# Four walks get a separate second one-hot tile and bank, and casts ahead of the first walk change place

### What is the reference?

```python
h = relu(layernorm(x)); x = x + L0(h)      # hyperbolic: rows scaled per node
    support = segment_sum(xt[src], dst)    # walk l0
h = relu(layernorm(x)); x = x + L1(h)      # attention, then 25 LIF steps: walks g1, ga, gb
h = relu(layernorm(x)); x = x + L2(h)      # by edge type, both directions: walks l2, l2b
h = relu(layernorm(x)); x = x + L3(h)      # two weighted convolutions: walks l3a, l3b
    out = segment_sum(h[src] * norm, dst)
```

### What does the change do?

Second blocks of l0, l2, l3a and l3b are built in EQ and summed in a bank of their own, ahead of the addition of the first block (as gb had it; `apart` is now every walk whose one-hots are in OH, and `halved` is what gb alone keeps). Ahead of walk l0: `edge_rows` and `chunk_ends` move into steps of `norm_groups`, the four column copies move from VectorE to ScalarE, the integer casts and the chunk table (`source_blocks`) move behind the row table, and ACC is zeroed by ScalarE in place of GpSimd.

```diff
+        SECOND_SUMS = {"l0": PS[:, 2880:3072], "gb": bank(2), "l2": bank(6), "l3a": bank(6), "l3b": bank(6)}
@@ gpsimd
-            pool.wait_ge(s_pair, 1)
-            pool.wait_ge(s_wt, 3)
-            pool.memset(ACC[:, :], 0.0).then_inc(s_zero, 1)
@@ tensor: aggregate
+                apart = onehots_ is OH
...
-                                sums(lambda t: rows(u, t), wk.more_onehot, before + w, 0, EQ, 2).then_inc(wk.more_sums, 1)
+                                sums(lambda t: rows(u, t), wk.more_onehot, before + w, 0, EQ, SECOND_SUMS[name]).then_inc(wk.more_sums, 1)
@@ scalar
             for req in requests["norms"]:
                 answer(*req)
+            act.wait_ge(s_cols, 1)
+            for k, column in enumerate((SRCF, DSTF, KEYF, WF)):
+                last = nc.scalar.activation(
+                    column[:, :].rearrange("p (b f) -> p b f", b=2),
+                    PS[:, 1024 * k:1024 * (k + 1)].rearrange("p (b f) -> p b f", b=2)[:, :, 0:4 * RP], ACT.Copy)
+            last.then_inc(s_wc, 1)
...
             nc.scalar.activation(WL2[:, NT4 * D:(NT4 + 1) * D], PS[:, 2048:2048 + D], ACT.Copy).then_inc(s_wc, 1)
+            act.wait_ge(s_pair, 1)
+            nc.scalar.activation(ACC[:, :], ONE[:, :].to_broadcast([P, NB * XW]), ACT.Copy, scale=0.0).then_inc(s_zero, 1)
             for req in requests["log"]:
                 answer(*req)
@@ vector
-            def edge_columns():
...
-                step(v.tensor_copy(cols(SRCF), columns(0)))
-                step(v.tensor_copy(cols(DSTF), columns(1)))
-                step(v.tensor_copy(cols(KEYF), columns(2)))
-                step(v.tensor_copy(cols(WF), columns(3)))
-                dve.sem_inc(s_wc, 1)
-
-            def source_blocks():
-
+            def source_rows():
+                dve.wait_ge(s_const, 9)
+                dve.wait_ge(s_wc, 1)
                 step(v.tensor_copy(SRCI[:, :], SRCF[:, :]))
                 dve.sem_inc(walks["l0"].free, RING)
+
+            def source_blocks():
+
                 step(v.tensor_copy(BLOCK_OF.bitcast(I32), SRCF[:, :]))
@@ vector: chunks
-                        if not apart:
+                        if joins:
                             with others(u % sets):
                                 with dve.Fori(0, more) as w:
...
@@ vector: ahead of walk l0
-            norm_groups("l0", X3, arrivals=X_PARTS, squares=5)
-            post()
-            edge_rows()
-            answered()
+            norm_groups("l0", X3, arrivals=X_PARTS, squares=5, between={NG + 2: edge_rows, NG + 3: chunk_ends})
+            ask()
...
-            chunk_ends()
...
             post()
-            edge_columns()
...
             post()
-            source_blocks()
+            source_rows()
             answered()
...
                 dve.sem_inc(s_tab, 1)
 
+            source_blocks()
             dve.wait_ge(s_in, 16 * N_LOADS)
```

More of the change, by code:

```diff
@@ L741, in sums, with aggregate @@
                         halfway()
-                    last = mm(bank(p if into is None else into)[:, 0:r.shape[1]], onehot(p, t, 1, onehots_), r, start=(t == 0), stop=(t == CT - 1))
+                    last = mm((bank(p) if into is None else into)[:, 0:r.shape[1]], onehot(p, t, 1, onehots_), r, start=(t == 0), stop=(t == CT - 1))
                 return last
-            def aggregate(name, rows_ready, rows, table=RANGES, parts=((NIT, None, None),), sets=1, onehots_=OH, apart=False):
+            def aggregate(name, rows_ready, rows, table=RANGES, parts=((NIT, None, None),), sets=1, onehots_=OH, halved=False):
                 wk = walks[name]
                 emptied = wk.added if onehots_ is OH else wk.joined
+                apart = onehots_ is OH
                 def chunk(i, u, beside):
@@ L757, in chunk @@
                     sums(lambda t: rows(u, t), wk.onehot, c + wk.turn * NCH, u % 2, onehots_,
-                         halfway=apart and (lambda: hold(pe, ot_ready, c + (NCH + 2)))).then_inc(wk.sums, 1)
+                         halfway=halved and (lambda: hold(pe, ot_ready, c + (NCH + 2)))).then_inc(wk.sums, 1)
                     with others(u % sets):
@@ L849, in _ @@
             aggregate("gb", lambda i, u: hold(pe, v_made, RING * i + (u + 1 + RING)),
-                      lambda u, t: VX[:, u * CT + t, :], apart=True)
+                      lambda u, t: VX[:, u * CT + t, :], halved=True)
             def typed_beside(g, t):
@@ L1225, in chunk_ends @@
                 dve.sem_inc(s_pair, 1)
-            def edge_columns():
[L1229 to L1233, removed]
-                dve.wait_ge(s_const, 9)
-                dve.wait_ge(s_cols, 1)
-                step(v.tensor_copy(cols(SRCF), columns(0)))
-                step(v.tensor_copy(cols(DSTF), columns(1)))
-                step(v.tensor_copy(cols(KEYF), columns(2)))
-                step(v.tensor_copy(cols(WF), columns(3)))
-                dve.sem_inc(s_wc, 1)
-            def source_blocks():
+            def source_rows():
+                dve.wait_ge(s_const, 9)
+                dve.wait_ge(s_wc, 1)
                 step(v.tensor_copy(SRCI[:, :], SRCF[:, :]))
                 dve.sem_inc(walks["l0"].free, RING)
+            def source_blocks():
                 step(v.tensor_copy(BLOCK_OF.bitcast(I32), SRCF[:, :]))
@@ L1261, in split, with norm_groups @@
                 tt(parts[2], scratch, parts[1], ALU.subtract)
-            def norm_groups(name, source, arrivals=(), squares=None):
+            def norm_groups(name, source, arrivals=(), squares=None, between={}):
                 k = norms[name]
@@ L1293, in norm_groups @@
                 for s in range(NG + parts[-1][1]):
+                    if s in between:
+                        between[s]()
                     for part, late in parts:
@@ L1354, in onehots @@
                 for t in range(CT):
-                    last = v.tensor_scalar(onehot(p, t), IOTA[:, bass.ds(b * P, P)], DSTF[:, bass.ds(c * CT + t, 1)],
+                    last = v.tensor_scalar(onehot(p, t, 1, of), IOTA[:, bass.ds(b * P, P)], DSTF[:, bass.ds(c * CT + t, 1)],
                                            weights[:, bass.ds(c * CT + t, 1)], ALU.is_equal, ALU.mult)
@@ L1364, in aggregate, with add @@
             def aggregate(name, result, F, weights=None, ahead=None, table=RANGES,
-                          parts=((NIT - 1, None, None),), sets=2, joins=False, apart=False, fold=None):
+                          parts=((NIT - 1, None, None),), sets=2, joins=False, halved=False, fold=None):
                 wk = walks[name]
                 of = OHB if joins else OH
-                n_first = CT // 2 if apart else CT
-                def add(b, p):
+                n_first = CT // 2 if halved else CT
+                apart = not joins
+                def add(b, source):
                     dest = result(b)
-                    return v.tensor_tensor(dest, dest, bank(p)[:, 0:F], ALU.add)
+                    return v.tensor_tensor(dest, dest, source[:, 0:F], ALU.add)
                 def join(p, k):
@@ L1389, in second_blocks @@
                             hold(dve, wk.more_sums, before + w + 1)
-                            add(b, 2).then_inc(wk.more_added, 1)
+                            add(b, SECOND_SUMS[name]).then_inc(wk.more_added, 1)
                         hold_here(dve, wk.more_added, before + more + 1)
@@ L1414, in chunks @@
                             fold_at(i, u)
-                        (add_joined(first, p) if joins else add(first, p)).then_inc(wk.added, 1)
-                        if not apart:
+                        (add_joined(first, p) if joins else add(first, bank(p))).then_inc(wk.added, 1)
+                        if joins:
                             with others(u % sets):
@@ L1421, in chunks @@
                                     hold(dve, wk.more_sums, before + w + 1)
[L1422 to L1426, removed]
+                                    hold(dve, wk.more_added, before + w + 1)
+                                    join(p, 2).then_inc(wk.more_joined, 1)
+                                    hold(dve, wk.more_joined, before + w + 1)
+                                    add_joined(b, 2).then_inc(wk.more_added, 1)
                         dve.nop(nofuse=True).then_inc(wk.free, 1)
@@ L1793, in _ @@
             weigh(0, 0, 16)
-            aggregate("gb", lambda b: ACC[:, bass.ds(b * XW, XW)], XW, None, ahead, apart=True)
+            aggregate("gb", lambda b: ACC[:, bass.ds(b * XW, XW)], XW, None, ahead, halved=True)
             DEN = SM[:, 0:NB * HEADS].rearrange("p (b h) -> p b h", h=HEADS)
```

### Where does the old version spend its time?

How to read it: one execution, slowest core, us unless ns; L and a number is a source line. 1 busy time by engine, 2 the same in 40 slices (tenths; PEclk the granted TensorE clock), 3 DMA queues, 4 the chain that set the end, 5 groups by cost and what they waited for, 6 DMA issues and landing times.

```text
span 7814.1 us, 83563 instructions
## 1 busy us (share of the span) xinstructions
PE 3289.1 (42%) x13888; PEld 2481.0 (32%) x13889; DVE 3329.6 (43%) x7516; ACT 1296.1 (17%) x2528; POOL 5654.9 (72%) x5838
## 2 busy tenths in 40 slices
PE   4554442000003664445555533333455545455553
PEld 3444442000002551124444411111244444444443
DVE  6445667000005668863333333333433333433334
ACT  3000002333332556750000000000100000100000
POOL 2777777777777776777777777777577777577775
PEclk6555555555556996665555555555555555555555
DMA  2222111555553441012222222222222222222222
GB/s 70 53 52 50 49 50 39 134 135 135 134 135 86 112 113 27 29 49 71 73 71 72 70 72 79 79 79 79 66 53 52 52 53 53 54 52 52 52 52 56
DMA packets 348726, 555.53 MB, mean 71 GB/s; under 512 B 121283, under 2 KB 200983, under 8 KB 348623
## 3 DMA queue, kind: packets, MB, share of 16 engines
q0 software_dynamic: 199680, 357.35, 19.4%
q1 hardware_dynamic: 148943, 197.20, 8.5%
HBM read 448.57 MB, written 105.56 MB: 71 GB/s over the span
## 4 chain that ended last, share of the span: by engine, by line
POOL 37%; issue 21%; PE 17%; DVE 12%; DMA 8%; DVEq 5%; ACT 0%; SPq 0%; ACTq 0%; POOLq 0%
POOL GATHERED L632 30%; PE PS L742 15%; POOL list_dram L645 6%; DMA GATHERED<-row_tab,SRCI 3%; DVE OH L1349 2%; DMA GATHERED<-typed_b_tab,PLACE 2%; DVEq L322 2%; DMA GATHERED<-gat_tab,SRCI 1%; DVE EX L1612 1%; DVE EQ L1376 1%; DMA gat_rows<-GATHERED 1%; DVE T L1171 1%; DVEq L324 1%; DVE OH L1355 1%; DVE PS L1565 1%
## 5 line engine op out<-in xcount | busy, mean ns | idle before, releaser
L742 PE MATMUL PS<-GATHERED,OH 128*128 128x128 f32 (+2 forms) x9216 | 2425.7, 442 | 2805.3 <-DVE OH L1349 928.4
L632 POOL DMA_INDIRECT GATHERED<-row_tab,SRCI x2496 | 2362.0, 946 | 944.8 <-issue 703.6
L742 PEld LDWEIGHTS PS<-GATHERED,OH 128*128 128x128 f32 (+1 forms) x9216 | 1902.0, 301 | 3388.4 <-issue 2057.4
L645 POOL DMA_INDIRECT list_dram<-REC,PLACE x832 | 915.1, 1100 | 287.1 <-issue 262.6
L632 POOL DMA_INDIRECT GATHERED<-typed_tab,KEYF x832 | 793.3, 953 | 253.5 <-issue 238.3
L632 POOL DMA_INDIRECT GATHERED<-typed_b_tab,PLACE x832 | 786.6, 945 | 262.6 <-issue 219.9
L632 POOL DMA_INDIRECT GATHERED<-gat_tab,SRCI x832 | 785.4, 944 | 253.6 <-issue 219.1
L1349 DVE TENSOR_TENSOR OH<-IOTA,PS 128x512 f32 (+5 forms) x976 | 614.8, 630 | 499.5 <-issue 477.7
L1355 DVE TENSOR_SCALAR OH<-IOTA,DSTF,WF 128x128 f32 x2048 | 580.3, 362 | 432.6 <-issue 404.4
L931 ACT ACTIVATE H<-T 128x896 f32<-128x896 f32 x35 | 33.5, 963 | 3239.3 <-DVEq L1943 2102.5
L804 PE MATMUL PS<-AMP,EQ 128*128 x832 | 60.0, 177 | 949.6 <-DVE EX L1699 934.4
(11 more groups left out here) (291 smaller groups left out, 3537.2 us busy)
## 6 DMA issues: line engine op xcount, KB each, us to landing
gat_rows<-GATHERED SPq DMA_DIRECT2D x208, 264.0 KB, 2.3
GATHERED<-gat_rows SPq DMA_DIRECT2D x208, 264.0 KB
GATHERED<-row_tab,SRCI POOLq DMA_INDIRECT x2496, 2.5
ROWI<-dst_rows SPq DMA_DIRECT2D x208, 128.0 KB, 3.9
typed_b_tab<-ACC SPq DMA_DIRECT2D x49, 384.0 KB, 2.4
list_dram<-REC,PLACE POOLq DMA_INDIRECT x832
GATHERED<-gat_tab,SRCI POOLq DMA_INDIRECT x832
GATHERED<-typed_tab,KEYF POOLq DMA_INDIRECT x832, 2.5
```

Source lines behind the costliest of these rows:

```text
L632: pool.indirect_dma_start(out=rows_at[:, u * CT + t, 0:width], out_offset=None, in_=table, in_offset=bass.IndirectOffsetOnAxis(ap=rows[:, ...
L645: pool.indirect_dma_start(out=list_dram, out_offset=bass.IndirectOffsetOnAxis(ap=PLACE[:, t:t + 1], axis=0), in_=REC[:, 2 * t:2 * t + 2], ...
L742: last = mm(bank(p if into is None else into)[:, 0:r.shape[1]], onehot(p, t, 1, onehots_), r, start=(t == 0), stop=(t == CT - 1))
```

### How long did it take before?

| | us |
|---|---|
| median of 3 runs | 7809.34 (7804.01 to 7813.75) |
| the profiled execution | 7815.82 |
| its span | 7814.1 |
| GpSimd busy | 5654.9 (72%) |
| VectorE busy | 3329.6 (43%) |
| TensorE busy | 3289.1 (42%) |
| ScalarE busy | 1296.1 (17%) |

### Faster or slower?

Faster: a run takes 0.59% less time than it did.

| | before | after |
|---|---|---|
| median, us | 7810.52 (5 runs) | 7767.1 (5 runs, 7751.83 to 7768.75) |
| ratio after to before | | 0.9941 (95% interval 0.9928 to 0.9953) |
| span of the profiled execution | 7814.1 | 7767.0 |
| mean granted TensorE clock | 0.563 | 0.583 |

The kernel is faster by 43.4 us by the medians, and the two profiled spans differ by 47.1 us. Three points of the trace split these 47.1 us: the first gather of walk l0, the first scatter of the list that GpSimd starts right behind that walk's last gather, and the end.

A forecast was written before the change was run, and what follows sets the result against it. GpSimd's gathers were taken to bound nearly all of the four walks, with VectorE the chain ahead of them and ranking in l0's second half. Gains of 30 + 11 = 41 us gave 7768 us, with 8 chances in 10 for 7752 to 7786.

The forecast's parts named there:

- GpSimd's gathers bound the four walks: All four walks: a gather every 1.25 us, 5.0 us a chunk; except the second half of l0, where VectorE also ranks.
- 30 of the 39 us: Second half of walk l0: of GpSimd's 39 us of stall 30 go; some stays behind the list work at the half.
- The extra that a second block costs: Second half of l0: falls from 4.8 to about 2.5 us, so four chunks take about 20.1 us and GpSimd bounds again.
- Two things were named: Walks' second blocks: second one-hot need not wait for the first addition; TensorE goes on without waiting for the second addition.
- VectorE sheds some 23 us of work there and 11 are won: Ahead of walk l0: VectorE loses 7.7, 4.3 and 10.8 us, but ScalarE's zeroing of about 6 us precedes the logarithm.
- The logarithm was reckoned for 115 us: Ahead of walk l0: ScalarE's answer, for which VectorE waits, comes at about 115 us instead of 126.
- The way to the other side: Slots freed later cost GpSimd about 0.5 us for each of some 190 second blocks: about 7860 us; slower overall 0.03.
- 30 and 11: Gains summed to 41 us: 30 from the second half of walk l0, 11 from the part ahead of it.

### Why was the prediction right?

**What bounds.** The step said that GpSimd's gathers bound the four walks, except the second half of the first, where VectorE ranks edges beside the walk. It held. The kernel with only the first walk changed has a ratio of 0.9937 to the kernel before, the fully changed one 0.9941, and each of the other three walks lasts the same within 1.8 us in all three kernels.

**The main cause, and its size.** The kernel is faster mainly because VectorE, with second blocks apart, no longer holds up GpSimd's gathers in the second half of the first walk. There VectorE took 5.34 us a chunk, above the 4.99 us of a chunk's gathers, and GpSimd had stood still for 39 us (51.2 us of waits for a freed slot, less 41 times 0.30 us of ordinary issue). VectorE now takes 4.96 us a chunk, and the stall is 4.5 us. The prediction took 30 of the 39 us, a share that it did not work out. That walk became 34.8 us shorter; with the second-block change alone it also took 1044 us instead of 1079, and that kernel saved 34 us (23 to 45). This is three quarters of the measured gain, and it is shown by both runs.

**One term in it was read from the dearest case.** The extra that a second block costs two chunks of this stretch was to fall from 4.8 to about 2.5 us, so that four chunks take 20.1 us. In the same place of after it fell to 3.2 (11.86 us against 8.64), and four chunks take 20.50 us, above the 20.0 us of their gathers. But the 4.8 us were those of the dearest second blocks. Over all 23 of them in the ranked half the extra was 3.9 us on average and fell to 2.7, close to the 2.5. Besides, a pair of chunks without a second block takes 0.19 us less than before, 5 us in all, which the prediction did not have. By the dearest case alone GpSimd would still be held up; by the average of the half, 4.96 us a chunk, it is not. A run of dear blocks is bridged by the ring of four chunks.

**The mechanism.** Two things were named: the second one-hot ahead of the first addition, and TensorE going on without waiting for the second addition. With TensorE made to wait again in this walk, and all else kept, 12 to 15 of the 34.8 us were lost. So some 20 to 23 us come with tile, bank and VectorE's order alone, and the rest only when TensorE is free too. Each has its own place. Where the ranking follows the second block's chunk, VectorE's order alone gives the gain (12.1 us a pair became 11.2 on average), because the second one-hot no longer waits for the first addition. Where the next chunk follows at once, most of it comes from TensorE: 13.5 us a pair became 11.6, and 13.1 with TensorE made to wait, since its next matmul then begins only 1.55 us behind the end of the addition. The expectation ahead of that run, that this half is nearly worthless, was wrong.

**Ahead of the walk.** The step was that VectorE sheds some 23 us of work there and 11 are won, since ScalarE takes over the zeroing of the accumulator in front of the logarithm that VectorE needs. The logarithm was reckoned for 115 us and VectorE went on at 115.08. From the last row-sum reduction to the first gather the stretch went from 69.15 to 57.64 us, 11.5 us; the first gather itself came 10.4 us earlier, because that reduction was 1.1 us later in the changed kernel's execution. The difference between the 22.8 us shed and the 11.5 us won is VectorE's new waits for ScalarE: 8.8 us at the logarithm and 2.4 us at the square root before it. With the zeroing put behind the bias rows the wait at the logarithm was 3.6 us and the stretch 52.5 us. With this part alone the kernel saved 15 us (8 to 23).

**The way to the other side.** The fear was that VectorE, waiting for the second sums before it adds the first, frees slots later, at 0.5 us for each of 190 second blocks. Its premise held and its price did not. From a chunk's one-hot ahead of the second block to the end of the last addition it was 4.06 us before (810.64 to 814.70) and is 4.53 now (791.17 to 795.70), 0.5 us more. But the next chunk's sums are then already made, so that its addition comes 6.46 us behind that one-hot instead of 7.89. In the other three walks GpSimd's waits for a freed slot stay at the 0.30 us of ordinary issue, and none of them got longer by more than 1.8 us.

**The sum.** 30 and 11 were forecast, 34.8 and 10.4 came, with 1.9 us from the rest of the span, and 7767.1 us by the median against 7768. That the total agrees to 1 us is luck: by the ratio's interval the change saved 37 to 56 us, and the two profiled spans differ by 47.1 us where the medians differ by 43.4. What is borne out is the mechanism, and each of the two sizes to within 5 us.

### What carries over to other kernels?

Where a steady producer (here the gathers, 5.0 us a chunk) feeds a ring, compare the consumer's time with the producer's by the average of the whole stage, with every kind of exception in it, and not by one stretch: 5.34 against 4.99 us a chunk over half of one walk was worth 35 us, while the same change in three other walks was worth nothing. Work moved off the critical engine has to be followed to where it lands in the other engine's order: 5.6 us of zeroing ahead of one small answer gave back 5.2 of the 16.7 us that the move could have won. Give exceptions a tile and a bank of their own, so that no engine has to wait for the exception to be finished before it takes the next regular piece.

### What did the runs show of the hardware?

- A cast of 208 elements on one partition took 5.60 us where GpSimd's memset of ACC had begun 0.22 us (before) or 0.08 us (second blocks alone) earlier, and ended 0.2 us (before) and 0.19 us behind it; the same cast without a memset beside it took 0.34 us. The Trainium skill, page "SBUF — State Buffer", section "Who interferes with whom", says that VectorE and GpSimd share one port pair, that casts can take it in VectorE's two-port modes, and that whichever issues first holds it for its whole instruction while the other is blocked. By that rule the cast would end with the memset, and the trace agrees. Which mode the cast ran in no run here shows. Some 5.3 of the 23 us that VectorE shed were this and not work.
- TensorE's mean granted clock rose where its sums now follow one another without a gap: 0.55 to 0.62 of full speed in the second half of l0 (680 to 1170 us), 0.57 to 0.61 in walk l2. Sums of one chunk took 2.06 us at the lower level (1.2 GHz; granted clock 0.50 from 792.5 to 794.6 us) and 1.13 us at the higher (2.4 GHz; 1.00 from 797.8 to 799.0 us). It is not what made the kernel faster. With the second blocks of l2 put back that walk's clock was 0.56 and it lasted 1044.4 us, against 1044.5 at 0.61. In l0 the fast sums (797.86 us) run while VectorE ranks, while the sums of second blocks, for which VectorE waits (792.59 us), took 2.06 us, and 2.09 before.
- Zeroing 128 x 6468 floats took 5.60 us on ScalarE, and 5.61 and 5.49 us on GpSimd in two profiled executions.
- TensorE, released by a semaphore, began its next matmul 1.55 us behind the end of the addition that it waited for; without that wait the next sums followed the last ones with no idle time.
- With the same instructions up to that point, VectorE's last row-sum reduction ahead of the first walk began at 73.6, 80.6, 81.7, 82.3 and 82.3 us in five profiled executions. A first gather at 130 or 138 us therefore says little by itself; stretches from a common event do. Why the start differs stays open.
